# Routing of a two-layer mixture-of-experts tower: experts chosen from the residual rows' logits, comparisons in 16 bits, and a shorter right side of the map

## The chip, the core and the metric

The kernel is one program on one core of a Trainium2 chip. The metric is the device time of one execution in microseconds (us), here the median of several runs. TensorE (PE) does the matrix products, its weight loads are shown as PEld; VectorE (DVE), ScalarE (ACT), GpSimd (POOL) and SyncE (SP) are the other engines, and 16 DMA engines move data.

## The reference, cut to what matters

Four images of 256 tokens give 1024 rows of 192 numbers (T = 8 blocks of 128 rows). A tokenizer is followed by two layers of attention and a feed-forward network of eight experts. Layer 0 sends each row to one expert, layer 1 to two. Only routing is touched here:

```python
# layer 0
logits = xt @ Ws + bs
probs = softmax(logits); routes = argmax(probs); prob_max = max(probs)
out = expert[routes](xt) * prob_max
# layer 1 (flat = layernorm(h))
probs = softmax(flat @ router_w.T)
topk_probs, topk_idx = top_k(probs, 2)
importance = probs.sum(axis=0)
running = 1 + 0.1 * (importance - 1) + 0.01
balanced = topk_probs / running[topk_idx]; balanced /= balanced.sum()
out = sum over the two of expert[topk_idx](flat) * balanced
```

Every row passes a layer normalisation, `(x - m) / sqrt(v + eps)`, ahead of each attention and each feed-forward network.

## The kernel before, in words

Each engine has its own list of instructions, written out by hand, and the lists meet at semaphores. `settle()` makes VectorE wait for its own earlier results. The order of the program is: tokenizer, spiking attention, `route(0)`, `mlp(0)`, linear attention over eight blocks, `route(1)`, `mlp(1)`, output.

`route(k)` makes the tables by which rows reach experts. Rows are sorted into tiles of 128 rows of one expert each: 15 tiles in layer 0 and 23 in layer 1 (`NT0`, `NT1`). On VectorE it finds the best expert of each row (`argmax_first`, two times in layer 1) from logits of 128x8x8 and gives a 16-bit one-hot to TensorE (`oh_ready`); TensorE counts ranks with triangular and all-one matrices (`rank_done`); VectorE turns them into a slot number for each row, splits it into the tile (`slot[:, 2]`, a multiple of 128) and the place in the tile (`slot[:, 1]`). The map is then inverted by matmuls: the left side `ohr` is a one-hot of the place (128x128 for each of 8 or 16 columns of rows), the right side `AB` has three parts of one column per tile each: number of the row's block, number in the block, and whether a slot is taken. TensorE sums 8 or 16 such products (`inv_done`), and VectorE reads from the sum `gid`, the row that each slot gathers, and `did`, the row that each slot's output goes to. `texpi` holds the expert of each tile. The name in a profile row is that of the memory: `AB` and `jmap` lie in `hT`.

`gid` releases GpSimd (`map_ready`), which gathers 128 rows per tile from memory (`xg`). `texpi` releases SyncE, which loads the first-layer weights of the tile's expert (`w_space<-in_w1a` or `in_w1b`): the first tile's at once, the second's only when the first gathered rows have landed (`rows0`). TensorE transposes the gathered tile, multiplies by the first-layer weights (`up`), ScalarE applies the activation, TensorE multiplies by the second-layer weights (`down`).

TensorE has `filler` matmuls (`ps<-ones`, 512 columns) where it would wait: 18 behind the last attention block and 10 at the head of `route(1)`, 16 between ranks and map, and others behind the map.

Between the attention of layer 1 and `route(1)` stand for each block t: VectorE's `out_stats` (norm 3, of the attention's output), GpSimd's `root(3, t)` (the power -1/2), VectorE's `next_stats` (adds the block to the residual row `H_all[:, t]`, whose last eight columns are the logits that the residual row would give, then mean and variance of norm 4), GpSimd's `root(4, t)` and `norm_out(t)`, which writes the normalised row and its logits to `xn_all`. SyncE stores each block to `xn_rows` for the gathers. For the last block VectorE normalises the eight logits itself (L2055) and GpSimd the 192 numbers.

## Time and profile before

| | |
|---|---|
| median of 3 runs | 330.36 us (330.11 to 331.26) |
| the profiled execution | 329.89 us, its span 328.0 us |
| granted TensorE clock, mean | 0.978 |
| PE busy | 294.6 us, 90% of the span |
| PEld busy | 237.8 us, 73% |
| DVE busy | 194.1 us, 59% |
| ACT busy | 140.1 us, 43% |
| POOL busy | 138.3 us, 42% |
| chain that ended last, by engine | PE 64%, DVE 19%, DMA 9%, issue 4%, ACT 2%, POOL 1% |

The busy share of TensorE contains its fillers, so it says little of how close the kernel is to TensorE's limit. The chain that ended last says which engine was waited for: VectorE holds 19% of it although it is busy for only 59% of the time. `route(0)` lies at about 80 to 88 us of the span, `route(1)` at about 228 to 240 us.

### The profile page before, as it was taken

Reading aid. Unit: us, or ns where it says so; the run is one execution under the profiler, and the core shown is the slowest. Engines: PE = TensorE matmul, PEld = TensorE weight load, DVE = VectorE, ACT = ScalarE, POOL = GpSimd, SP = SyncE. Lnnn points to the kernel's source line nnn. Section 1 sums busy time; section 2 is a strip of 40 time slices with the busy share of each in tenths; the row PEclk is TensorE's granted clock in tenths of the full one; section 3 lists DMA queues with packets and bytes.
Section 4 is the critical chain, followed back from the end, with each engine's and each line's share of the span. In section 5 each row is a group of like instructions: output and inputs, shape, how many; then the busy total and the mean of one; then the engine's idle time right before and its main releaser. Section 6 shows DMA issues by size and latency. Waiting matters only on the chain.

```text
span 328.0 us, 9233 instructions
## 1 busy us (share of the span) xinstructions
PE 294.6 (90%) x3404; PEld 237.8 (73%) x3404; DVE 194.1 (59%) x596; ACT 140.1 (43%) x324; POOL 138.3 (42%) x159
## 2 busy tenths in 40 slices
PE   8899898988989999999988999998769999999920
PEld 3884555676469999999877777774338899999920
DVE  6992545483834544442546888776847556555516
ACT  3232444543728666667343335440024445445500
POOL 4771100040283644322032566865054666765320
PEclk9999999999999999999999999999799999999985
DMA  6744999011179666620300000000038676777127
GB/s 184 143 115 148 419 402 329 0 44 54 36 236 290 209 194 184 194 85 26 99 0 2 4 23 14 13 15 29 9 103 276 215 205 173 212 209 200 38 82 241
DMA packets 23624, 44.72 MB, mean 136 GB/s; under 512 B 4980, under 2 KB 14328, under 8 KB 23592
## 3 DMA queue, kind: packets, MB, share of 16 engines
q1 hardware_dynamic: 16504, 34.27, 32.8%
q0 software_dynamic: 4160, 7.72, 8.7%
q10 hardware_dynamic: 2928, 2.29, 2.4%
q8 instruction: 21, 0.34, 0.4%
q14 instruction: 11, 0.09, 0.1%
HBM read 37.59 MB, written 6.69 MB: 135 GB/s over the span
## 4 chain that ended last, share of the span: by engine, by line
PE 64%; DVE 19%; DMA 9%; issue 4%; ACT 2%; POOL 1%; SPq 1%; DVEq 0%; POOLq 0%
PE ps L703 60%; PE ps L706 4%; DMA y_rows<-ys,did 2%; DMA xg<-xn_rows,gid 2%; DMA w2a<-in_low 2%; DVE w_space L1976 1%; DMA w_space<-in_w1a 1%; DMA w2a<-y_rows 1%; DVE stats L1610 1%; DVE ohr L1786 1%; DVE w_space L1530 1%; DVE w2a L1524 1%; DVE w_space L1973 1%; DVE mv L1612 1%; DVE H L2010 1%
## 5 line engine op out<-in xcount | busy, mean ns | idle before, releaser
L703 PE MATMUL ps<-xgT,w_space 64*128 64x128 f32 x1092 | 69.8, 276 | 1.5 <-DMA w_space<-in_w1a 0.8
L703 PEld LDWEIGHTS ps<-xgT,w_space 64*128 64x128 f32 x1092 | 65.0, 188 | 5.5 <-issue 2.9
L703 PE MATMUL ps<-w_space,hT 64*128 64x192 f32 x728 | 67.5, 329 | 0.5 <-DVE ys L1884 0.5
L703 PEld LDWEIGHTS ps<-w_space,hT 64*128 64x128 f32 x728 | 58.8, 188 | 0.9 <-issue 0.6
L635 POOL DMA_INDIRECT y_rows<-ys,did x36 | 36.3, 1010 | 51.9 <-DVE ys L1884 51.9
L626 POOL DMA_INDIRECT xg<-xn_rows,gid x38 | 36.9, 971 | 38.3 <-DVE did L1813 24.8
L703 PE MATMUL ps<-ones 128*128 128x512 bf16 x152 | 40.4, 411 | 1.2 <-DVE ones L1501 1.2
L602 POOL TENSOR_TENSOR rstd<-var_eps,mhalf 128x1 f32<-128x1 f32 (+1 forms) x28 | 16.6, 592 | 53.6 <-DVE var_eps L1616 53.4
L1867 DVE COPY xgT<-ps 128x256 f32<-128x256 f32 x38 | 16.1, 424 | 30.7 <-PE ps L706 24.8
L1385 ACT ACTIVATE w_space<-w2b 128x768 f32 x23 | 19.4, 844 | 28.5 <-PE ps L703 20.3
L1372 ACT ACTIVATE hT<-ps,b1a 128x128 f32<-128x128 f32 x90 | 24.9, 378 | 10.8 <-PE ps L703 10.8
L703 PEld LDWEIGHTS ps<-ones 128*128 128x128 bf16 x152 | 15.3, 106 | 19.2 <-issue 6.5
L703 PE MATMUL ps<-region 32*128 32x256 f32 (+5 forms) x216 | 22.7, 323 | 0.8 <-issue 0.6
L1878 DVE TENSOR_TENSOR ys<-ps,b2a 128x192 f32<-128x192 f32 x15 | 5.4, 357 | 27.3 <-PE ps L703 25.2
L1377 ACT ACTIVATE hT<-ps 128x512 f32<-128x512 f32 x23 | 13.7, 597 | 17.5 <-PE ps L703 17.5
L703 PEld LDWEIGHTS ps<-region 32*128 32x128 f32 (+4 forms) x216 | 16.9, 157 | 5.4 <-issue 3.8
L1385 ACT ACTIVATE w_space<-w2a 128x1152 f32 x15 | 17.6, 1171 | 7.3 <-PE ps L703 6.0
L1450 ACT ACTIVATE region<-ps,cst 128x256 f32<-128x256 f32 x16 | 6.7, 470 | 29.5 <-PE ps L703 29.5
L703 PE MATMUL ps<-xT,wqk 64*128 64x128 f32 x240 | 18.1, 279 | 1.2 <-DVE H L1994 0.9
L703 PEld LDWEIGHTS ps<-xT,wqk 64*128 64x128 f32 x240 | 16.6, 188 | 3.1 <-issue 3.1
L703 PE MATMUL ps<-region,xT 64*128 64x288 f32 x96 | 13.8, 420 | 1.8 <-ACT xT L1283 1.8
L1882 DVE COPY ys<-ps 128x192 f32<-128x192 f32 x23 | 8.2, 358 | 11.7 <-PE ps L703 9.6
(231 smaller groups left out, 468.6 us busy)
## 6 DMA issues: line engine op xcount, KB each, us to landing
w_space<-in_w1b SPq DMA_DIRECT2D x23, 384.0 KB
w_space<-in_w1a SPq DMA_DIRECT2D x15, 576.0 KB, 4.0
w2a<-in_w2a SPq DMA_DIRECT2D x8, 576.0 KB, 7.6
w2b<-in_w2b SPq DMA_DIRECT2D x8, 384.0 KB, 12.7
xn_rows<-xn SPq DMA_DIRECT2D x16, 96.0 KB, 1.6
region<-bn_rows ACTq DMA_DIRECT2D x2, 384.0 KB
b2a<-in_b2a SPq DMA_DIRECT2D x1, 768.0 KB, 13.2
y_rows<-ys SPq DMA_DIRECT2D x1, 768.0 KB, 11.4
```

Source lines behind the costliest of these rows:

```text
L602: nc.gpsimd.tensor_tensor(rstd[:, norm, first:first + n], var_eps[:, norm, first:first + n], mhalf[:, first:first + n], ALU.pow).then_inc( ...
L626: pool.indirect_dma_start(out=xg[:, s % XB, :], out_offset=None, in_=xn_rows[k], in_offset=bass.IndirectOffsetOnAxis(gid[k][:, s:s + 1], 0 ...
L635: pool.indirect_dma_start(out=y_rows[k], out_offset=bass.IndirectOffsetOnAxis(did[k][:, j:j + 1], 0), in_=ys[:, j % 2, :], in_offset=None) ...
L703: return nc.tensor.matmul(o, l, r, start=start, stop=stop)
L706: return nc.tensor.transpose(o, i, idn)
L1372: last = act.activation(hT[:, b, f, :], bank(2 + 2 * b + f // (F // P // 2), P, P, f % (F // P // 2) * P), fn, bias=b1a[:, bass.ds(e * (F ...
L1377: act.activation(hT[:, b, 0:F // P, :].rearrange("p (h c) n -> p h (c n)", h=2), ps[:, 2 + 2 * b:4 + 2 * b, 0:W], fn).then_inc(m["act"], 1)
L1385: act.activation(w2s[:, b, 0:C * D], w2[:, :, :, :].rearrange("p e f d -> p (e f d)")[:, bass.ds(e * (C * D), C * D)], ACT.Copy)
L1450: act.activation(qm[:, u, :, e, :], q, ACT.Silu, scale=cst[:, C_HEAD2 + e:C_HEAD2 + e + 1])
L1867: v.tensor_copy(xgT[:, b, 0:2, :].rearrange("p c (h n) -> p c h n", h=2), tokens)
L1878: v.tensor_tensor(ys[:, b, :], bank(bk, P, D), b2a[:, bass.ds(e * D, D)], ALU.add).then_inc(half_summed, 1)
L1882: v.tensor_copy(ys[:, b, :], bank(bk, P, D)).then_inc(half_summed, 1)
```

## The change

- **Selection in layer 1.** `route(1)` chooses both experts from `H_all[:, :, D:XW]`, the logits of the residual rows. It no longer waits for the normalised rows, and VectorE's own normalisation of the last block's logits is gone. The last block's mean and variance of norm 4 are taken after the one-hot has been given to TensorE. The softmax still needs normalised logits; their maximum and the subtraction now stand behind the one-hots of the place, behind a wait for `xn_last`, 8.
- **Comparisons in 16 bits.** Three tables `iota16` (128x512), `J16` (128x368) and `tok16` are made once, behind `pick(5)`; slots are copied to `slot16`. The comparisons have 16-bit operands throughout, and the index of the row is now innermost, with step one. TensorE therefore reads `ohr` with a step of four elements and `AB` with a step of 8 or 16.
- **Two parts of the right side.** The number in the block is stored with 128 added, so a slot is free where the sum is below 128; the third part isn't multiplied any more (30 or 46 columns in place of 45 or 69).
- **Order behind the map.** `gid` is made ahead of the last steps of `texpi`. In layer 0 the comparison `jmap` stands ahead of the wait for the map, in layer 1 behind `gid`.
- **GpSimd's order at the end of the attention.** `root(3, 7)` stands ahead of `norm_out(6)`.
- Two early buffers (`t1`, `t2`) move to `hT` to make room.

```diff
@@ -120,7 +120,7 @@
     row = (t % HALF) * TOKENS + (t // HALF) * P
     for k in range(2):
         c[:, C_TOK + k * T:C_TOK + (k + 1) * T] = (k * ROWS + row[None, :]) // P
-        c[:, C_TOK + (2 + k) * T:C_TOK + (3 + k) * T] = p[:, None]
+        c[:, C_TOK + (2 + k) * T:C_TOK + (3 + k) * T] = P + p[:, None]
     c[:, C_ROW:C_ROW + NT1] = 2 * ROWS + np.arange(NT1) * P + p[:, None]
...
+        t1, t2 = (hT[0:DH, u].rearrange("p c n -> p (c n)")[:, 0:512] for u in range(2))
         short = hT[0:DH].rearrange("p u c n -> p u (c n)")[:, :, 0:4 * P]
 
-        AB = hT[:, 0].rearrange("p c n -> p (c n)")[:, 0:2 * T * 3 * NT1 // 2].bitcast(BF16).rearrange("p (i a j) -> p i a j", i=2 * T, a=3)
+        AB_all = hT[:, 0].rearrange("p c n -> p (c n)")[:, 0:2 * T * 3 * NT1 // 2].bitcast(BF16)
+        iota16 = sb("iota16", [P, P, 4], BF16)
+        J16 = sb("J16", [P, NT1, 2 * T], BF16)
+        tok16 = sb("tok16", [P, 2 * T], BF16)
+        slot16 = sb("slot16", [P, 2, 2 * T], BF16)
         jmap = hT[:, 1].rearrange("p c n -> p (c n)")[:, 0:NT1 * (E - 1)].rearrange("p (j e) -> p j e", j=NT1)
         ohr_all = sb("ohr", [P, T * P])
-        ohr = ohr_all[:, :].bitcast(BF16).rearrange("p (i n) -> p i n", n=P)
+        ohr = ohr_all[:, :].bitcast(BF16).rearrange("p (q n i) -> p q n i", n=P, i=4)
+
+        def maps(k):
+
+            n, nt = T * (k + 1), (NT0, NT1)[k]
+            return AB_all[:, 0:3 * n * nt].rearrange("p (a j i) -> p a j i", a=3, j=nt)
...
             def norm_out(t):
 
-                root(4, t, 1, t + 1)
                 pool.wait_ge(rstd_ready[4], t + 1)
-                n = XW if t < T - 1 else D
-                nc.gpsimd.tensor_scalar(xn_all[:, t, 0:n], H_all[:, t, 0:n], mv[:, 4, t, 0:1], rstd[:, 4, t:t + 1],
+                nc.gpsimd.tensor_scalar(xn_all[:, t, :], H_all[:, t, :], mv[:, 4, t, 0:1], rstd[:, 4, t:t + 1],
                                         ALU.subtract, ALU.mult).then_inc(xn_last, 1)
...
@@ -684,7 +690,7 @@
             norm_in(2)
             pool.wait_ge(router_ready, 2)
             for t in range(T + 1):
-                if t >= 1:
+                if 1 <= t < T:
                     root(3, t - 1, 1, t)
                 if HALF <= t + 1 < T:
                     queries_decayed(t + 1)
@@ -693,7 +699,13 @@
                 if t < T:
                     residual(t)
                 if t >= 1:
+                    root(4, t - 1, 1, t)
+                if 1 <= t < T - 1:
                     norm_out(t - 1)
+                if t == T - 1:
+                    root(3, T - 1, 1, T)
+                    norm_out(t - 1)
+            norm_out(T - 1)
             mlp(1)
 
...
-                    last = mm(bank(6, P, 3 * nt), ohr[:, i, :], AB[:, i, :, 0:nt], i == 0, i == n - 1)
+                    last = mm(bank(6, P, 2 * nt), ohr[:, i // 4, :, i % 4],
+                              maps(k)[:, 0:2, :, i].rearrange("p a j -> p (a j)"), i == 0, i == n - 1)
                 last.then_inc(inv_done, 1)
                 if k == 0:
                     pe.wait_ge(lw_in, 144)
@@ -1586,6 +1599,9 @@
                 v.tensor_tensor(wqkv[half], wqkv[half], spread(inv[half, h * QKV:(h + 1) * QKV], 1, [D2, 3, QKV]), ALU.mult
                                 ).then_inc(bnw_ready, 1)
             pick(5)
+            v.tensor_copy(iota16[:, :, :], spread(cst[:, C_IOTA:C_IOTA + P], 2, [P, P, 4]))
+            v.tensor_copy(J16[:, :, :], spread(cst[:, C_J:C_J + NT1], 2, [P, NT1, 2 * T]))
+            did_(v.tensor_scalar(tok16[:], cst[:, C_TOK:C_TOK + 2 * T], -1.0, None, ALU.add))
 
             def output_weights(part):
...
                 K = k + 1
                 n = K * T
+
+                def texp_early():
+
+                    did_(v.tensor_tensor(jmap[:, 0:nt, :],
+                                         cst[:, C_J128:C_J128 + nt * (E - 1)].rearrange("p (j e) -> p j e", j=nt),
+                                         spread(cnt[:, 2, 0:E - 1], 1, [P, nt, E - 1]), ALU.is_ge))
+                    settle()
+
                 if k == 0:
                     dve.wait_ge(logit_done, 1)
-                else:
-                    dve.wait_ge(xn_last, T - 1)
-                src = bank(2, P, T * E).rearrange("p (t e) -> p t e", t=T) if k == 0 else xn_all[:, :, D:XW]
+                src = bank(2, P, T * E).rearrange("p (t e) -> p t e", t=T) if k == 0 else H_all[:, :, D:XW]
                 if k == 0:
                     dve.wait_ge(rw_in, 48)
                     did_(v.tensor_tensor(lg[:], src, spread(bsr[:], 1, [P, T, E]), ALU.add))
@@ -1747,8 +1769,10 @@
                     argmax_first(ohs[:], tops[:, 1], spread(sm[:, 4, :], 2, [P, T, E]))
                     v.tensor_tensor(oh16[:].rearrange("p (t e) -> p t e", t=T), tops[:, 0], tops[:, 1], ALU.add
                                     ).then_inc(oh_ready, 1)
-
-                v.tensor_tensor(lg[:], src, spread(sm[:, 1, :], 2, [P, T, E]), ALU.subtract).then_inc(shift_ready, 1)
+                    norm_stats(4, H[:, T - 1, :], T - 1)
+                    norm_var(4, T - 1)
+                else:
+                    v.tensor_tensor(lg[:], src, spread(sm[:, 1, :], 2, [P, T, E]), ALU.subtract).then_inc(shift_ready, 1)
 
                 dve.wait_ge(rank_done, k + 1)
                 did_(v.tensor_scalar(cnti[:, 0, :], bank(4, P, E), float(P - 1), None, ALU.add))
@@ -1773,28 +1797,29 @@
                 did_(v.tensor_scalar(slot[:, 2, 0:n], slot[:, 0, 0:n], -P, None, ALU.bitwise_and))
                 did_(v.tensor_scalar(slot[:, 1, 0:n], slot[:, 0, 0:n], P - 1, None, ALU.bitwise_and))
                 settle()
-                did_(v.tensor_tensor(AB[:, 0:n, 2, 0:nt], spread(cst[:, C_J:C_J + nt], 1, [P, n, nt]),
-                                     spread(slot[:, 2, 0:n], 2, [P, n, nt]), ALU.is_equal))
-                settle()
-                did_(v.tensor_tensor(AB[:, 0:n, 0, 0:nt], AB[:, 0:n, 2, 0:nt],
-                                     spread(cst[:, C_TOK:C_TOK + n], 2, [P, n, nt]), ALU.mult))
-                did_(v.tensor_tensor(AB[:, 0:n, 1, 0:nt], AB[:, 0:n, 2, 0:nt],
-                                     spread(cst[:, C_TOK + 2 * T:C_TOK + 2 * T + n], 2, [P, n, nt]), ALU.mult))
+                did_(v.tensor_copy(slot16[:, :, 0:n], slot[:, 1:3, 0:n]))
+                settle()
+                AB = maps(k)
+                did_(v.tensor_tensor(AB[:, 2], J16[:, 0:nt, 0:n], spread(slot16[:, 1, 0:n], 1, [P, nt, n]), ALU.is_equal))
+                settle()
+                did_(v.tensor_tensor(AB[:, 0], AB[:, 2], spread(tok16[:, 0:n], 1, [P, nt, n]), ALU.mult))
+                did_(v.tensor_scalar(AB[:, 1], AB[:, 2], cst[:, C_TOK + 2 * T:C_TOK + 2 * T + 1], None, ALU.mult))
                 settle()
 
                 for i in range(0, n, 4):
-                    v.tensor_tensor(ohr[:, i:i + 4, :], spread(cst[:, C_IOTA:C_IOTA + P], 1, [P, 4, P]),
-                                    spread(slot[:, 1, i:i + 4], 2, [P, 4, P]), ALU.is_equal).then_inc(ohr_ready, 1)
-                did_(v.tensor_tensor(jmap[:, 0:nt, :],
-                                     cst[:, C_J128:C_J128 + nt * (E - 1)].rearrange("p (j e) -> p j e", j=nt),
-                                     spread(cnt[:, 2, 0:E - 1], 1, [P, nt, E - 1]), ALU.is_ge))
-                settle()
-                did_(v.tensor_reduce(texp[:, 0:nt], jmap[:, 0:nt, :], AX, ALU.add))
-                settle()
-                v.tensor_copy(texpi[k][:, 0:nt], texp[:, 0:nt]).then_inc(texp_ready, 1)
+                    v.tensor_tensor(ohr[:, i // 4], iota16[:, :, :], spread(slot16[:, 0, i:i + 4], 1, [P, P, 4]), ALU.is_equal
+                                    ).then_inc(ohr_ready, 1)
+                if k == 1:
+                    dve.wait_ge(xn_last, T)
+                    did_(v.tensor_reduce(sm[:, 1, :], xn_all[:, :, D:XW], AX, ALU.max))
+                    settle()
+                    v.tensor_tensor(lg[:], xn_all[:, :, D:XW], spread(sm[:, 1, :], 2, [P, T, E]), ALU.subtract
+                                    ).then_inc(shift_ready, 1)
+                else:
+                    texp_early()
                 dve.wait_ge(inv_done, k + 1)
 
-                high, low, taken_slot = (bank(6, P, nt, a * nt) for a in range(3))
+                high, low = (bank(6, P, nt, a * nt) for a in range(2))
                 did_(v.tensor_copy(dmp[:, 0, 0:nt], low))
                 settle()
                 number = v.scalar_tensor_tensor(gid[k][:, 0:nt], high, float(P), dmp[:, 0, 0:nt], ALU.mult, ALU.add)
@@ -1805,10 +1830,14 @@
                     settle()
                     v.tensor_scalar(gid[k][:, 0:nt], gid[k][:, 0:nt], ROWS - 1, None, ALU.bitwise_and
                                     ).then_inc(map_ready, 1)
+                    texp_early()
+                did_(v.tensor_reduce(texp[:, 0:nt], jmap[:, 0:nt, :], AX, ALU.add))
+                settle()
+                v.tensor_copy(texpi[k][:, 0:nt], texp[:, 0:nt]).then_inc(texp_ready, 1)
+                did_(v.scalar_tensor_tensor(dmp[:, 1, 0:nt], dmp[:, 0, 0:nt], float(P), cst[:, C_ROW:C_ROW + nt],
+                                            ALU.is_lt, ALU.mult))
+                settle()
                 did_(v.scalar_tensor_tensor(dmp[:, 0, 0:nt], high, float(P), dmp[:, 0, 0:nt], ALU.mult, ALU.add))
-                did_(v.tensor_scalar(dmp[:, 1, 0:nt], taken_slot, -1.0, 1.0, ALU.mult, ALU.add))
-                settle()
-                did_(v.tensor_tensor(dmp[:, 1, 0:nt], dmp[:, 1, 0:nt], cst[:, C_ROW:C_ROW + nt], ALU.mult))
                 settle()
                 v.tensor_tensor(did[k][:, 0:nt], dmp[:, 1, 0:nt], dmp[:, 0, 0:nt], ALU.add).then_inc(map_ready, 1)
 
...
                 settle()
-                norm_stats(4, H[:, t, :], t)
-                norm_var(4, t)
+                if t < T - 1:
+                    norm_stats(4, H[:, t, :], t)
+                    norm_var(4, t)
 
             from_memory(0)
             from_memory(1)
@@ -2051,11 +2081,6 @@
                     state_copy(t + 1)
             out_stats(T - 1)
             next_stats(T - 1)
-            dve.wait_ge(rstd_ready[4], T)
-            did_(v.tensor_scalar(xn_all[:, T - 1, D:XW], H_all[:, T - 1, D:XW], mv[:, 4, T - 1, 0:1], rstd[:, 4, T - 1:T],
-                                 ALU.subtract, ALU.mult))
-            settle()
-
             route(1)
```

VectorE at the end of the attention and in the selection of layer 1. `H` is the residual rows, `xn` the normalised ones, `tops` and `oh` the one-hots. Before:

```order
L2010 SCALAR_TENSOR_TENSOR H<-w_space,rstd,H 128x200
L1610 BN_STATS stats<-H 128x6
L1612 BN_AGGR mv<-stats 128x2
L1616 TENSOR_SCALAR var_eps<-mv 128x1
L2055 TENSOR_SCALAR xn<-H,mv,rstd 128x8
L1738 TENSOR_REDUCE sm<-xn 128x8
L1711 TENSOR_TENSOR tops<-xn,sm 128x64
...
L1748 TENSOR_TENSOR oh<-tops 128x64
L1751 TENSOR_TENSOR lg<-xn,sm 128x64
L1754 TENSOR_SCALAR cnti<-ps 128x8
```

and now:

```order
L2039 SCALAR_TENSOR_TENSOR H<-w_space,rstd,H 128x200
L1760 TENSOR_REDUCE sm<-H 128x8
L1727 TENSOR_TENSOR tops<-H,sm 128x64
...
L1770 TENSOR_TENSOR oh<-tops 128x64
L1626 BN_STATS stats<-H 128x6
L1628 BN_AGGR mv<-stats 128x2
L1632 TENSOR_SCALAR var_eps<-mv 128x1
L1778 TENSOR_SCALAR cnti<-ps 128x8
```

The statistics moved from ahead of the selection to behind the one-hot, and the instruction that read GpSimd's root is gone.

VectorE in layer 1 from the slots to the row numbers. `hT<-cst,slot` and `hT<-J,slot` are comparisons for `AB`, `ohr` the one-hots of the place, `gid` the row numbers, `texpi` the tiles' experts. Before:

```order
L1774 TENSOR_SCALAR slot<-slot 128x16
L1776 TENSOR_TENSOR hT<-cst,slot 128x16x23
L1779 TENSOR_TENSOR hT<-hT,cst 128x16x23
L1781 TENSOR_TENSOR hT<-hT,cst 128x16x23
L1786 TENSOR_TENSOR ohr<-cst,slot 128x512 x4
L1788 TENSOR_TENSOR hT<-cst,cnt 128x161
L1792 TENSOR_REDUCE texp<-hT 128x23
L1794 CAST texpi<-texp 128x23
L1798 COPY dmp<-ps 128x23
L1800 SCALAR_TENSOR_TENSOR gid<-ps,dmp 128x23
L1806 TENSOR_SCALAR gid<-gid 128x23
```

and now:

```order
L1800 CAST slot<-slot 128x32
L1803 TENSOR_TENSOR hT<-J,slot 128x368
L1805 TENSOR_TENSOR hT<-hT,tok 128x368
L1806 TENSOR_SCALAR hT<-hT,cst 128x368
L1810 TENSOR_TENSOR ohr<-iota,slot 128x512 x4
L1814 TENSOR_REDUCE sm<-xn 128x8
L1816 TENSOR_TENSOR lg<-xn,sm 128x64
L1823 COPY dmp<-ps 128x23
L1825 SCALAR_TENSOR_TENSOR gid<-ps,dmp 128x23
L1831 TENSOR_SCALAR gid<-gid 128x23
L1747 TENSOR_TENSOR hT<-cst,cnt 128x161
L1836 CAST texpi<-texp 128x23
```

One cast came in, the softmax's two steps stand behind the one-hots, and the experts of the tiles come behind the row numbers.

GpSimd at the end of the attention: `rstd` is a root, `xn<-H` a normalisation, `H<-H,lnw` the residual addition. Before:

```order
L665 TENSOR_TENSOR H<-H,lnw 128x200
L602 TENSOR_TENSOR rstd<-var_eps,mhalf 128x1
L672 TENSOR_SCALAR xn<-H,mv,rstd 128x200
L602 TENSOR_TENSOR rstd<-var_eps,mhalf 128x1 x2
L672 TENSOR_SCALAR xn<-H,mv,rstd 128x192
```

and now:

```order
L673 TENSOR_TENSOR H<-H,lnw 128x200
L610 TENSOR_TENSOR rstd<-var_eps,mhalf 128x1 x2
L678 TENSOR_SCALAR xn<-H,mv,rstd 128x200
L610 TENSOR_TENSOR rstd<-var_eps,mhalf 128x1
L678 TENSOR_SCALAR xn<-H,mv,rstd 128x200
```

The root of norm 3 of the last block moved ahead of the normalisation of the block before.

## Rows read from the trace of the kernel before

**Rows 1.** Chain that ended last, layer 0's start: start us, us, what.
```profile
88.06 4.00 DMA xg<-xn_rows,gid
92.82 4.38 DMA w_space<-in_w1a
97.34 2.28 PE ps L703 x36
```

**Rows 2.** The same chain, layer 1's start.
```profile
240.02 3.47 DMA xg<-xn_rows,gid
243.49 0.14 issue
243.62 0.36 PE ps L706 x4
```

**Rows 3.** Timeline of VectorE, layer 1: start us, us, engine, line, what.
```profile
223.74 0.15 DVE L1616 TENSOR_SCALAR var_eps<-mv 128x1 f32<-128x1 f32 x1
225.63 0.43 DVE L2010 SCALAR_TENSOR_TENSOR H<-w_space,rstd,H 128x200 f32<-128x200 f32 x1 [1.41 <-POOL rstd L602]
227.85 0.22 DVE L1738 TENSOR_REDUCE sm<-xn 128x8 f32<-128x64 f32 x1
230.68 0.22 DVE L1748 TENSOR_TENSOR oh<-tops 128x64 bf16<-128x64 f32 x1
231.56 0.17 DVE L1754 TENSOR_SCALAR cnti<-ps 128x8 int32<-128x8 f32 x1 [0.53 <-PE ps L703]
233.80 0.54 DVE L1776 TENSOR_TENSOR hT<-cst,slot 128x368 bf16<-128x368 f32 x1
...
235.41 2.50 DVE L1786 TENSOR_TENSOR ohr<-cst,slot 128x512 bf16<-128x512 f32 x4
238.54 0.18 DVE L1794 CAST texpi<-texp 128x23 int32<-128x23 f32 x1
239.05 0.18 DVE L1806 TENSOR_SCALAR gid<-gid 128x23 int32<-128x23 int32 x1
```

**Rows 4.** Timeline of GpSimd, end of the attention.
```profile
223.94 1.04 POOL L672 TENSOR_SCALAR xn<-H,mv,rstd 128x200 f32<-128x200 f32 x1
224.94 0.56 POOL L602 TENSOR_TENSOR rstd<-var_eps,mhalf 128x1 f32<-128x1 f32 x1
```

**Rows 5.** Timeline of TensorE, layer 1.
```profile
222.92 6.21 PE L703 MATMUL ps<-ones 128*128 128x512 bf16 x28
230.96 0.20 PE L703 MATMUL ps<-oh,tri 128*128 128x64 bf16 x1 [1.83 <-DVE oh L1748]
...
231.38 5.23 PE L703 MATMUL ps<-ones 128*128 128x512 bf16 x16
```

**Rows 6.** Window: stretch, us, busy us by engine, PEclk, DMA, GB/s.
```profile
232.00:233.00 1.00, 1.00 (x3) 0.30 (x2) 0.90 (x4) 0.00 (x0) 0.00 (x0) 0.50 0.00 0
```

**Rows 7.** Timeline of all engines, layer 0.
```profile
81.91 3.62 PE L703 MATMUL ps<-ones 128*128 128x512 bf16 x16
84.19 0.28 DVE L1776 TENSOR_TENSOR hT<-cst,slot 128x120 bf16<-128x120 f32 x1
85.02 1.29 DVE L1786 TENSOR_TENSOR ohr<-cst,slot 128x512 bf16<-128x512 f32 x2
86.37 0.27 PE L703 MATMUL ps<-hT,ohr 128*128 128x45 bf16 x4 [0.33 <-DVE ohr L1786]
87.11 0.17 DVE L1800 SCALAR_TENSOR_TENSOR gid<-ps,dmp 128x15 int32<-128x15 f32 x1
88.02 10.27 SPq L554 DMA_DIRECT2D w_space<-in_w1a  x4
```

**Rows 8.** Timeline of SyncE's queue, layer 1.
```profile
239.46 6.22 SPq L554 DMA_DIRECT2D w_space<-in_w1b  x3
```

**Rows 9.** Groups by shape: line, engine, what, xcount, busy us, mean ns.
```profile
L1786 DVE TENSOR_TENSOR ohr<-cst,slot 128x512 bf16<-128x512 f32 x6 | 3.8, 686 | 0.1
L1517 DVE TENSOR_SCALAR w2b<-w2a 128x512 bf16<-128x512 bf16 x12 | 3.8, 369 | 0.4 <-ACT w2a L1241 0.4
L706 PEld LDWEIGHTS ps<-cst,xn 128*96 128x96 f32 x16 | 1.7, 137 | 1.9 <-issue 1.9
L706 PEld LDWEIGHTS ps<-cst,w_space 128*96 128x96 f32 x8 | 1.0, 168 | 0.0
```

**Rows 10.** The gathers' line: time from issue to landing, 38 gathers.
```profile
DMA to landing us min/median/max: 2.6/3.5/4.9
```

**Rows 11.** Timeline of VectorE, tokenizer.
```profile
33.67 0.62 DVE L1635 BATCH_NORM_STATS2 stats<-H 128x6 f32<-128x192 f32 x2 [5.53 <-ACT H L1276]
```

4 lines of the change are left out of this document (1 added, 3 removed).

## The prediction

> **What bounds the kernel now.** I read the granted clock and the busy shares first, then the chain that ended last in order of time, then the timelines of the two places where that chain leaves TensorE in the code that changes. The reader is to see that the two experts' stages run on TensorE without a gap once they have started, so that the kernel's length is set by when they start. Both starts look alike: VectorE makes the row numbers, GpSimd's first gather follows (4.00 us in layer 0 with the next weights behind it, 3.47 us in layer 1), then TensorE [rows 1, 2]. What comes ahead of the row numbers is a chain of VectorE and partly TensorE, and each microsecond taken out of it is a microsecond of the kernel, as long as nothing else is late next.
>
> In layer 1 the chain begins with the last block's residual addition at 225.63, which waited 1.41 us for GpSimd's root. From there to the selection pass 2.22 us (227.85), the selection takes 2.83 (one-hot at 230.68), ranks and slots come until 233.80, the three steps of the right side until 235.41, the four one-hots of the place until 237.91, and the row numbers are out of the step at 239.05 [rows 3]. In layer 0 the same pieces are 84.19, 85.02 and 87.11 [rows 7]. Neither wait is TensorE's work: it has only fillers there, and in layer 1 they end at 222.92 + 6.21 = 229.13, then it idles 1.83 us [rows 5].
>
> **The change, layer 1, up to the ranks.** The variance of norm 3 is ready at 223.74 + 0.15 = 223.89 [rows 3], but the root starts at 224.94, behind a normalisation of 1.04 us [rows 4]. Put ahead of it, the root starts 0.97 earlier, and so does the addition, at 224.66. Behind the addition (0.43 and 0.03 to the next) the selection now starts at once: 0.46 in place of 2.22. It starts at 225.12, and the one-hot at 227.95, 2.73 earlier. Here is what is late next: TensorE is in its fillers until 229.13, and these hang on nothing that moves. So the ranks start at 229.13 and not 230.96: of 2.73 us, 1.83 are gained and 0.90 are left lying.
>
> What moved behind the one-hot costs nothing: the three statistics steps fit into the 2.22 us together with a root of 0.56, a wait and a step on VectorE, so they take at most 1.4 and are done by 229.4, while VectorE's next step can start at 229.13 + 0.60 = 229.73 (231.56 − 230.96 [rows 3, 5]). GpSimd's last root and normalisation (0.56 + 1.04 [rows 4], ending at about 231.2) are wanted by the softmax steps at 234.6 and, through a store, by the gather at 236.4. Behind them on GpSimd stand only the gathers. The late `norm_out(6)` has nothing behind it that is sooner.
>
> **Layer 1, from ranks to row numbers.** From 229.73 the unchanged steps take 2.24 (233.80 − 231.56): 231.97. The cast of the slots adds one short step, 0.20: 232.17. Now the comparisons. No row of before has a two-operand step of VectorE with 16-bit operands throughout. With two f32 operands 128x512 takes 0.686; a one-operand 16-bit step of that shape takes 0.369 [rows 9]. These are my two bounds; I take 0.42, close to the second, as the data type is what the two rows differ in most. From 0.22 for 64 elements [rows 3] and 0.686 for 512, an f32 step is 0.154 + 1.04 ns per element, so 0.42 means half of the part per element, and 368 elements fall from 0.54 to 0.35. The Trainium skill, "VectorE: DVE Perf Modes", section "The perf-mode tier table (the rule you actually need)", has tensor_tensor at twice its rate when all is 16-bit with step one; by that rule the sum is the same, and by it the old `AB` steps, 16-bit but with an f32 second operand, had to run at the full price, as rows 3 show for the first of them.
>
> The three steps of the right side took 235.41 − 233.80 = 1.61; less 3 × 0.19 that is 1.04: the first one-hot starts at 233.21. The four one-hots took 2.50 = 3 pitches of 0.605 + 0.686; now 3 × 0.34 + 0.42: the last ends at 234.65. TensorE starts 0.06 later and needs 0.27 for four matmuls of 45 columns [rows 7], here 46: 234.98. The fillers between ended by then (16 × 0.222 from 229.55, at 233.1). The copy and the two steps up to the last one of `gid` start within 0.45. It starts at 235.43 and not 239.05: 3.62 us gained. The softmax's two steps (0.25 each) lie between the last one-hot and TensorE's end and are hidden; uncovered they would cost 0.3.
>
> **Layer 0.** 84.19 + 0.20 for the cast; three steps took 0.83, each of 120 elements now 0.07 shorter: one-hots from 85.02, as before. The last ends at 85.02 + 0.34 + 0.42 = 85.78, TensorE (fillers until 81.91 + 3.62 = 85.53) ends at 86.11, `gid` starts at 86.34 in place of 87.11 [rows 7]: 0.77 gained. The three tables cost about 1.5 us at 28 us, where VectorE idles for 5.53 us [rows 11]: nothing.
>
> **What is given back.** (1) In layer 1 the first weights were issued 0.56 ahead of the gather (239.46 and 240.02 [rows 2, 8]). Now two steps of 161 elements and a cast follow `gid`: weights at 237.16, gather at 235.43 + 0.97 = 236.40. They travel at the same time, as in layer 0, where the two are 0.04 apart and the gather takes 0.53 longer [rows 1, 2, 7]. The layer 1 tile has two thirds of the columns: +0.35. Bounds are the fastest and the slowest gather, 2.6 and 4.9 [rows 10]. In layer 0 both were already together: 0. (2) TensorE reads its operands with a step. Bound below: nothing. Near row: transposes whose f32 weights are read with a step of four need 168 ns per load against 137 [rows 9]. Only the last group of four is exposed: 0.05 in each layer, 0.10.
>
> The Trainium skill, "SBUF — State Buffer", section "Door 1: The DMA port swizzle (why `[64,N]` ≈ `[32,N]`)", speaks against the change here: a step past 16 bytes leaves each access on a line of its own and pays. `AB`'s step in layer 1 is 32 bytes. With 46 columns, even a doubled read of 46 columns adds some 20 ns to each matmul, and the sum moves by under 0.1. No row of before has such a step.
>
> **Sum.** 0.77 + 3.62 − 0.35 − 0.10 = 3.94 us. The profiled execution goes from 329.89 to 325.95; the median shown, 330.36, is 0.47 above it: **326.4 us**. Later stages move with their start: each transfer there is issued by a step that moves too.
>
> **Rivals.**
> - *The 16-bit steps don't get cheaper.* All of them at f32 price: layer 1 has the one-hots from 231.97 + 0.20 + 1.61 = 233.78, the last ends at 236.28, `gid` at 237.06: 1.99. Layer 0: 0.04. With the same givebacks, without the second, 1.68: 328.7. For it: all `AB` steps wrote 16 bits at full price; against: the 16-bit row of 0.369.
> - *The first weights are late next.* They move by only 2.30 in layer 1 (239.46 to 237.16) and by 0.1 in layer 0, since `texpi` is now made behind `gid`. If TensorE's first products wait for them, these are the gains: 2.30 + 0.1 − 0.1 = 2.3, 328.1. Against: before, TensorE waited for the gather.
> - *Gather and weights collide fully.* 4.9 us in both layers: 1.43 in place of 0.35, and 0.90: gain 1.96, 328.4.
> - *TensorE's clock falls all the same.* Before, it idled 1.83 us and then had the 1.2 GHz level (0.50 at 232 to 233 [rows 6]), so that 16 fillers took 5.23 us [rows 5]. Now it comes to the ranks without idling. If the clock fell anyway, the fillers would end at 234.78, 16 matmuls at 0.07 each at 235.9, 0.9 later than above: 327.3.
> - *The stepped reads stall TensorE: slower.* The 24 map matmuls follow each other at 0.07 because loads run beside matmuls. If a stepped load had to stand alone, each would take 0.14 + 0.20 = 0.34 (a load of rows 9 and a lone matmul of rows 5). Layer 1's map would end at 233.69 + 16 × 0.34 = 239.13 and `gid` start at 239.58; layer 0's at 88.5. With the collision that is 2.25 us more than before: 332.6. It decides from 0.25 us per matmul, where the gain is nothing. For it: 168 against 137 ns; against: that is a quarter, not three times.
>
> **How the numbers follow.** Forecast 0.62 (own range 325.0 to 327.3), clock 0.05, late weights 0.08, collision 0.09, 16 bits without effect 0.08, stalled reads 0.04, and 0.04 for a gain that is eaten by parts of these together and leaves no change. The low end has 16-bit steps at 0.369 (0.3 less), no stepped-read cost (0.1) and a gather of 2.6 (another 1.0); the high end takes in the case of f32 prices, 328.7. The bound of no change is 0.3%, 1.0 us: faster below 329.4. Faster 0.92, same 0.04, slower 0.04.
>
> **What would show it.** Right: no wait of the last addition for a root behind a normalisation; TensorE's fillers running into the ranks with no gap and the clock at 1.00 up to the map; 128x512 one-hots at 0.42; `gid` 3.6 earlier against the end of the attention's last block; the gather in layer 1 at 3.8 from issue. Wrong: one-hots at 0.68; the first product of a stage waiting for its weights; map matmuls far apart while their one-hots are ready; or a gain that is there at the gather and gone at the end.

## The result, and the profile after

The changed kernel takes 329.16 us (median of 10 runs, 327.54 to 331.19), the kernel before in the same session 330.49 (10 runs, 329.84 to 331.26). The ratio is 0.995 with an interval of 0.9925 to 0.9974: 1.3 us faster, where 3.9 were forecast. The profiled execution took 329.14 us, its span 327.3, with a mean granted clock of 0.981. A second measurement of the same program (e1 below) gave 329.34 and 0.9959 (0.9937 to 0.9982).

| | before | after |
|---|---|---|
| profiled execution, span | 329.89, 328.0 us | 329.14, 327.3 us |
| granted TensorE clock, mean | 0.978 | 0.981 |
| PE busy | 294.6 us, 90% | 293.9 us, 90% |
| DVE busy | 194.1 us, 59% | 193.4 us, 59% |
| chain, share of PE | 64% | 70% |
| chain, share of DVE | 19% | 14% |
| chain, share of DMA | 9% | 9% |

VectorE lost 5 points of the chain, so its work did leave the path. TensorE took 6 points, so more of its own work, fillers included, stands there now. The chain of the changed kernel at the two starts (start us, us, what), against rows 1 and 2:

```profile
89.36 4.63 DMA xg<-xn_rows,gid
...
94.75 4.42 DMA w_space<-in_w1a
...
238.64 4.43 DMA xg<-xn_rows,gid
243.81 3.40 DMA w_space<-in_w1b
```

Both first gathers are longer (4.00 to 4.63, 3.47 to 4.43), layer 0's is issued 1.30 *later* than before, and in layer 1 a wait for second weights has come into the chain.

**Layer 0.** Timeline of TensorE of the changed kernel (start us, us, engine, line, what, idle before and releaser), to be read beside rows 7:

```profile
81.91 0.20 PE L715 MATMUL ps<-oh,tri 128*128 128x64 bf16 x1 [0.73 <-DVE oh L1735]
...
82.33 5.30 PE L715 MATMUL ps<-ones 128*128 128x512 bf16 x16
87.47 0.62 PE L715 MATMUL ps<-hT,ohr 128*128 128x30 bf16 x8
```

and its windows (stretch, us, busy us of PE, PEld, DVE, ACT, POOL, PEclk, DMA share, GB/s):

```profile
82.00:84.00 2.00, 2.00 (x21) 0.97 (x22) 1.54 (x7) 1.72 (x7) 0.00 (x0) 0.61 0.00 0
84.00:86.00 2.00, 2.00 (x7) 0.72 (x6) 1.79 (x10) 2.00 (x9) 0.00 (x0) 0.54 0.00 0
```

The 16 fillers between ranks and map took 3.62 us before and 5.30 now: the granted clock was 0.61 and 0.54, so at the 1.2 GHz level for most of the time from 82 to 86 us. In this execution TensorE had idled 0.73 us ahead of the ranks. It had done so before too (0.72), where the clock stayed at 1.00. VectorE's timeline shows who was late:

```profile
85.50 0.76 DVE L1810 TENSOR_TENSOR ohr<-iota,slot 128x512 bf16<-128x512 bf16 x2
...
88.20 0.17 DVE L1823 COPY dmp<-ps 128x15 f32<-128x15 f32 x1 [1.76 <-PE ps L715]
88.41 0.17 DVE L1825 SCALAR_TENSOR_TENSOR gid<-ps,dmp 128x15 int32<-128x15 f32 x1
```

The one-hots of the place were ready at 85.50 + 0.76 = 86.26, but the map could not start until the fillers ended, and VectorE then waited 1.76 us for TensorE. The row numbers came at 88.41 and not at 87.11 [rows 7].

**Layer 1.** VectorE's timeline, against rows 3:

```profile
226.66 0.58 DVE L2039 SCALAR_TENSOR_TENSOR H<-w_space,rstd,H 128x200 f32<-128x200 f32 x1 [0.42 <-POOL rstd L610]
227.27 0.22 DVE L1760 TENSOR_REDUCE sm<-H 128x8 f32<-128x64 f32 x1
...
230.10 0.23 DVE L1770 TENSOR_TENSOR oh<-tops 128x64 bf16<-128x64 f32 x1
...
231.56 0.17 DVE L1778 TENSOR_SCALAR cnti<-ps 128x8 int32<-128x8 f32 x1 [0.56 <-PE ps L715]
...
235.15 1.43 DVE L1810 TENSOR_TENSOR ohr<-iota,slot 128x512 bf16<-128x512 bf16 x4
...
237.24 0.18 DVE L1823 COPY dmp<-ps 128x23 f32<-128x23 f32 x1 [0.27 <-PE ps L715]
...
237.67 0.18 DVE L1831 TENSOR_SCALAR gid<-gid 128x23 int32<-128x23 int32 x1
...
238.47 0.18 DVE L1836 CAST texpi<-texp 128x23 int32<-128x23 f32 x1
```

The last addition waits 0.42 us for a root and not 1.41, the selection starts right behind it, the four one-hots take 1.43 and not 2.50. TensorE's timeline, against rows 5:

```profile
224.93 6.21 PE L715 MATMUL ps<-ones 128*128 128x512 bf16 x28
230.97 0.19 PE L715 MATMUL ps<-oh,tri 128*128 128x64 bf16 x1
...
231.38 3.61 PE L715 MATMUL ps<-ones 128*128 128x512 bf16 x16
235.63 1.57 PE L715 MATMUL ps<-hT,ohr 128*128 128x46 bf16 x16 [0.64 <-DVE ohr L1810]
...
243.21 0.34 PE L718 MATMUL ps<-cst,xg 64*128 64x64 f32 x4 [1.37 <-DMA xg<-xn_rows,gid]
...
244.87 0.94 PE L715 MATMUL ps<-xgT,w_space 64*128 64x128 f32 x12 [0.35 <-DVE xgT L1898]
...
247.35 1.61 PE L715 MATMUL ps<-xgT,w_space 64*128 64x128 f32 x24 [0.69 <-DMA w_space<-in_w1b]
```

The fillers run into the ranks with no idle time, and the 16 behind them take 3.61 us at full clock, not 5.23. From the start of the fillers behind the attention (222.92 before, 224.93 now) the last step of `gid` is 12.74 us away and was 16.13: 3.39 gained. But all of it sits behind a start that is 2.01 later, 1.97 of it from layer 0's start (the 36 products of rows 1 at 97.34 now begin at 99.31).

The account of the profiled execution, up to TensorE's last products (308.35 before, 307.60 now): +0.41 ahead of routing (where the change has nothing to do), +0.89 until layer 0's row numbers, +0.63 its gather, +0.08 until the end of the attention, −3.39, +0.96 for layer 1's gather, and −0.33 behind it. The sum is −0.75.

### The profile page after: what moved, and what is told of

Read it like the earlier page. It is cut to its first block, busy times and chain, and to the rows that moved or that the text cites. A ratio compares the mean times of both kernels' runs of the same rounds, so it can differ in the third digit from the quotient of the medians.

```text
span 327.3 us, 9236 instructions
## 1 busy us (share of the span) xinstructions
PE 293.9 (90%) x3404; PEld 238.3 (73%) x3404; DVE 193.4 (59%) x599; ACT 140.1 (43%) x324; POOL 138.9 (42%) x159
## 4 chain that ended last, share of the span: by engine, by line
PE 70%; DVE 14%; DMA 9%; issue 3%; ACT 2%; SPq 1%; ACTq 0%; POOL 0%; DVEq 0%; POOLq 0%
PE ps L715 66%; PE ps L718 4%; DMA xg<-xn_rows,gid 3%; DMA w2a<-y_rows 2%; DMA w2a<-in_low 1%; DVE w_space L2005 1%; DMA w_space<-in_w1a 1%; DMA w_space<-in_w1b 1%; DVE stats L1626 1%; DVE w2b L1530 1%; DVE w_space L1543 1%; DVE w2a L1537 1%; DVE w_space L2002 1%; DMA y_rows<-ys,did 1%; DVE stats L1698 1%
## 5 line engine op out<-in xcount | busy, mean ns | idle before, releaser
L715 PE MATMUL ps<-ones 128*128 128x512 bf16 x152 | 39.5, 403 | 1.2 <-DVE ones L1514 1.2
L715 PE MATMUL ps<-w2a,w2b 128*128 128x192 bf16 x144 | 12.7, 246 | 2.8 <-DVE w_space L1543 2.1
```

The costliest lines, as they stand in the source:

```text
L715: return nc.tensor.matmul(o, l, r, start=start, stop=stop)
```

## The experiments

Theory A: the new order sends the first weights behind the gather and not ahead of it, and the gather pays for it. Theory B: TensorE's clock falls to its lower level in part of the executions, and the fillers that this stretches now stand on the path. Rival C: the part of the change that was to shorten VectorE's chain is worth less than priced. The sessions ran on different chips, and the kernel before differs between them by up to 1.1 us, so each run is compared with the kernel before of its own session. All ratios are to that kernel. e1 to e4 share one (before: 330.55, 25 runs), e5 to e8 one (329.93, 17 runs), e9 and e10 one (331.06, 17 runs).

**e1: the changed kernel, unaltered.**

> The changed kernel once more, unaltered. In its first profile the 16 fillers between ranks and map of layer 0 took 5.30 us at a clock of 0.57, where the kernel before took 3.62 us at 1.00, and this cost 1.66 us of the gain. Theory A (the fall of the clock in layer 0 is chance, an execution has it or not): another execution has these fillers at 3.6 us, gid of layer 0 starts 0.8 us ahead of the kernel before, and the executions scatter over 3 us as before (327.5 to 331.2). Theory B (the change causes it): 5.3 us again. Both expect the first gathers at 4.4 to 4.7 us from issue to landing, 0.6 and 1.0 us longer than before.

329.34 us (12 runs, 327.63 to 331.29). Its profiled execution shows a fall of the clock in layer 0 again, and one more in layer 1. Windows of e1:

```profile
80.00:82.00 2.00, 2.00 (x8) 0.81 (x7) 1.24 (x6) 0.60 (x1) 0.00 (x0) 0.53 0.00 0
...
244.00:245.00 1.00, 0.85 (x4) 0.37 (x4) 0.39 (x2) 0.00 (x0) 0.56 (x1) 0.50 0.45 100
245.00:246.00 1.00, 1.00 (x12) 1.00 (x12) 0.00 (x0) 0.00 (x0) 0.00 (x0) 0.50 0.91 326
...
247.00:248.00 1.00, 1.00 (x16) 0.88 (x14) 0.92 (x4) 0.25 (x1) 0.74 (x1) 0.81 0.56 206
```

and its TensorE timeline:

```profile
80.40 1.87 PE L715 MATMUL ps<-ones 128*128 128x512 bf16 x4
...
82.66 4.04 PE L715 MATMUL ps<-ones 128*128 128x512 bf16 x16
...
243.00 0.34 PE L718 MATMUL ps<-cst,xg 64*128 64x64 f32 x4 [1.90 <-DMA xg<-xn_rows,gid]
...
244.66 1.65 PE L715 MATMUL ps<-xgT,w_space 64*128 64x128 f32 x12 [0.15 <-issue]
```

In layer 0 this fall is not the first one over again. It came *ahead* of the ranks: the four fillers before them took 1.87 us (1.02 in the first profile) and ran into the ranks, so that TensorE did not idle there. It was cheaper too. From the start of the last logits products to `gid` are 9.16 us in the first profile (79.25 to 88.41), 8.11 in e1 (79.36 to 87.47) and 7.78 in e3 below, which has no fall: a fall cost 1.38 us there and 0.33 here. The profiles of e8 and e10 have e1's kind, at 8.12 us both.

In layer 1 the gather took 4.97 us from issue, TensorE idled 1.90 us for it, and the clock then was at its lower level for *real* products: 12 took 1.65 us and not 0.94. In this profile the longer gather cost twice, by itself and by the clock behind it. In those of after, e3 and e7, where TensorE idled 1.37, 1.42 and 1.61 us for it, the clock stayed at 1.00.

**e2: the experts of the tiles ahead of the map.** `texpi` is finished before VectorE waits for the map, in both layers, as it was in the kernel before. The softmax's two steps of layer 1 go behind `did`. All else is the changed kernel.

```diff
-                if k == 1:
-                    dve.wait_ge(xn_last, T)
...
-                else:
-                    texp_early()
+                texp_early()
+                did_(v.tensor_reduce(texp[:, 0:nt], jmap[:, 0:nt, :], AX, ALU.add))
+                settle()
+                v.tensor_copy(texpi[k][:, 0:nt], texp[:, 0:nt]).then_inc(texp_ready, 1)
                 dve.wait_ge(inv_done, k + 1)
```

> The changed kernel with the tiles' experts (texpi) made ahead of the wait for the map in both layers, as in the kernel before, and the softmax's two steps of layer 1 behind the map. Theory A (first weights and first gather collide because texpi comes behind gid): in layer 1 the gather lands 3.5 us from its issue and not 4.4, and in layer 0 4.0 and not 4.6, gid starts 0.1 to 0.3 us later; 1.0 to 1.5 us faster than the changed kernel. Theory B (the gather is slower for another reason, its own row order or the state of the queues): gathers stay at 4.4 and 4.6 us and the kernel is 0.2 us slower.

326.38 us (6 runs, 325.14 to 327.27), ratio 0.9873 (0.9846 to 0.9899): 2.96 less than e1, 4.2 less than before. All instructions of the change are still there; only their order behind the one-hots differs. Its chain:

```profile
88.47 3.98 DMA xg<-xn_rows,gid
...
237.28 3.85 DMA xg<-xn_rows,gid
```

and, in its timeline, the issues of the weights:

```profile
88.42 0.36 SPq L562 DMA_DIRECT2D w_space<-in_w1a  x1
...
236.71 11.21 SPq L562 DMA_DIRECT2D w_space<-in_w1b  x5
```

The weights are issued 0.05 and 0.57 ahead of the gather; in the changed kernel they are 0.62 and 0.75 behind it (89.98 and 239.39). The gathers are 0.65 and 0.58 shorter. That is theory A. The softmax's steps, which moved too, are not what is gained: from the start of the fillers behind the attention to `gid` of layer 1 are 12.79 us, and 12.74 in the changed kernel. The granted clock was 1.00 from 80 to 84 us, so part of the 2.96 is theory B's.

**e3: a longer filler ahead of the ranks of layer 0.** One number of the changed kernel, so that TensorE isn't idle for 0.73 us there.

```diff
-                filler((4, 10)[k], 7)
+                filler((7, 10)[k], 7)
```

> The changed kernel with 7 instead of 4 fillers at the head of the routing of layer 0, so that TensorE doesn't idle for 0.73 us ahead of the ranks. Theory A (that idle time lets the clock fall): the 16 fillers behind the ranks take 3.6 us in the profile, gid of layer 0 comes 1.7 us earlier than in the first profile of the changed kernel, and the scatter of the executions shrinks; median 0.5 to 1.5 us lower. Theory B (idle time of 0.73 us isn't the cause): 5.3 us again or a clock that falls in some executions as before; same median as the changed kernel.

327.78 us (10 runs), ratio 0.9929 (0.9905 to 0.9952): 1.56 less than e1. Its TensorE timeline:

```profile
79.72 1.67 PE L715 MATMUL ps<-ones 128*128 128x512 bf16 x7
...
81.89 3.61 PE L715 MATMUL ps<-ones 128*128 128x512 bf16 x16
85.53 0.73 PE L715 MATMUL ps<-hT,ohr 128*128 128x30 bf16 x8
```

No idle time, no fall, and the row numbers at 86.58. The gathers stay long (4.57 and 4.49). By the medians e1 to e3 is 1.56 and e3 to e2, the order, 1.40; by the ratios they are 1.0 and 1.85. (Only e3 has the longer filler; e5 below is the step of the order alone.) That the first is the clock of layer 0 is not shown: the intervals of e1 and e3 overlap, one fall there cost 1.38 or 0.33 us in the profiles, and in e1, e8 and e10 it began before the place where e3 adds its fillers (in e8 already at 79 to 80 us). For it speaks that the mean clock was 0.976 or less in 7 of e1's 12 runs and in 1 of e3's 10.

**e4: the selection alone.** The kernel before with the first and the fifth part of the change only: layer 1's selection from `H_all`, the last statistics behind the one-hot, the softmax's steps behind the one-hots of the place, and `root(3, 7)` ahead of `norm_out(6)`.

```diff
-                else:
-                    dve.wait_ge(xn_last, T - 1)
...
-                src = bank(2, P, T * E).rearrange("p (t e) -> p t e", t=T) if k == 0 else xn_all[:, :, D:XW]
+                src = bank(2, P, T * E).rearrange("p (t e) -> p t e", t=T) if k == 0 else H_all[:, :, D:XW]
```

> The kernel before with only the selection from the residual rows' logits and GpSimd's order changed (layer 1); comparisons, three-part right side and the order of texpi and gid as before. By the prediction's terms the ranks of layer 1 start 1.83 us earlier with no gap behind the fillers and the clock stays at 1.00, gid comes 1.8 to 2.2 us earlier, the gather keeps its 3.5 us as texpi stays ahead of gid: 1.8 us faster than the kernel before. The rival: TensorE's start in layer 1 is held by something else that doesn't move (first write-back, second weights), and the end moves by under 1 us.

328.81 us (10 runs), ratio 0.995 (0.9932 to 0.9967): 1.74 less than before, where 1.83 was the term of the sum. Its TensorE timeline:

```profile
222.75 6.21 PE L707 MATMUL ps<-ones 128*128 128x512 bf16 x28
228.79 0.19 PE L707 MATMUL ps<-oh,tri 128*128 128x64 bf16 x1
```

The ranks follow the fillers without idling, as in the changed kernel. From the fillers' start the ranks come 2.00 us earlier than before and `gid` 1.49, since in this version the softmax's two steps stand uncovered ahead of `texpi`. By the medians this one part of the change is worth as much as the whole change or more (1.74 against 1.2 in the same session; the intervals overlap). From e4 to e2, which adds the 16-bit comparisons and the two parts of the right side, are another 2.43 (1.8 with the ratio of e9, the same program once more), where 0.77 + 1.79 = 2.56 was the price. So rival C explains 0.1 us, or 0.8 at most.

**e5 and e6: e2 with fillers added.** e5 is e2 with e3's number. e6 is e5 with nine fillers in place of six behind the importance sums of layer 1.

> texpi ahead of the wait (as in e2) and 7 fillers at the head of the routing of layer 0 (as in e3). Theory A (the missing gain is made of two things that add: first weights and first gather collide, and TensorE's clock falls in some executions in layer 0): against e3 this takes away the collision alone, 0.65 + 0.9 us and what a longer wait does to the clock, so 1.5 to 2 us below e3's 327.8, at 326.0, and no execution above 327.5. Theory B (e2 was as fast as it was because none of its 6 executions had the fall in layer 0): this comes out at e2's 326.4 or below it and its scatter is the same.

> e5 with 9 instead of 6 fillers between the router's sum and the first gathered rows of layer 1, so that TensorE idles 0.1 and not 0.8 us there. If the clock falls at the start of the experts of layer 1 in some executions (as in e1's profile, 1.90 us idle and then 3.2 us at 0.50), they go: median 0 to 0.4 us lower than e5. If idle time of 0.8 us there never lets it fall: same as e5, or 0.1 slower where the fillers end behind the gather.

326.53 us (6 runs), ratio 0.9873 (0.9832 to 0.9913), and 326.79 (6 runs), 0.989 (0.9849 to 0.9931). Against e3, which differs from e5 by the order alone, the ratio falls by 0.0056, 1.85 us. The 326.0 expected of e5 did not come, nor e6's small gain: against e2 nothing is gained. By their mean clocks, 0.980 to 0.985, e2's runs had hardly a fall that fillers could have prevented.

**e7: the other way round, in the kernel before.** Of the whole change only the order behind the map: `gid` ahead of `texpi`, with the comparison `jmap` ahead of the wait in layer 0 and behind `gid` in layer 1. Nothing is added or taken out.

```diff
                     v.tensor_scalar(gid[k][:, 0:nt], gid[k][:, 0:nt], ROWS - 1, None, ALU.bitwise_and
                                     ).then_inc(map_ready, 1)
+                    did_(v.tensor_tensor(jmap[:, 0:nt, :],
...
+                did_(v.tensor_reduce(texp[:, 0:nt], jmap[:, 0:nt, :], AX, ALU.add))
+                settle()
+                v.tensor_copy(texpi[k][:, 0:nt], texp[:, 0:nt]).then_inc(texp_ready, 1)
```

> The kernel before with nothing changed but the order behind the map: gid ahead of texpi, jmap ahead of the wait in layer 0 and behind gid in layer 1, as in the changed kernel. Theory A (the order alone makes the collision): gathers take 4.6 us in layer 0 and 4.4 to 4.9 in layer 1 in place of 4.0 and 3.5, gid comes 0.3 and 0.7 us earlier, so the start of the experts moves by +0.3 and +0.3 us, and the kernel is 0.5 to 1.5 us slower than before. Theory B (the collision needs the shorter chain): gathers stay at 4.0 and 3.5 us and the kernel is 1 us faster.

331.24 us (12 runs) against 329.93, ratio 1.0036 (1.0012 to 1.0061): slower. Its chain:

```profile
88.19 4.70 DMA xg<-xn_rows,gid
...
240.46 4.77 DMA xg<-xn_rows,gid
```

and, in its timeline, the weights and TensorE in layer 1:

```profile
88.81 6.30 SPq L554 DMA_DIRECT2D w_space<-in_w1a  x3
...
231.70 0.20 PE L703 MATMUL ps<-oh,tri 128*128 128x64 bf16 x1 [1.83 <-DVE oh L1748]
...
232.12 3.61 PE L703 MATMUL ps<-ones 128*128 128x512 bf16 x16
...
241.21 6.21 SPq L554 DMA_DIRECT2D w_space<-in_w1b  x3
```

Weights 0.62 and 0.75 behind the gather, as in the changed kernel; gathers 0.70 and 1.30 longer than in rows 1 and 2. So theory A is shown from both sides, and no profile speaks against it. With the weights ahead the first gather took 3.88 to 4.00 us in layer 0 and 3.47 to 3.85 in layer 1 (before, e2, e4, e5, e9); with the weights behind, 4.57 to 4.77 and 4.43 to 4.97 (after, e1, e3, e7, e10).

This profile says something on the clock as well. TensorE idled 1.83 us ahead of the ranks of layer 1, exactly as in rows 5, and here the clock stayed at 1.00: 16 fillers in 3.61 us.

**e8: no first weights beside the first gather.** In the changed kernel SyncE waits for the gathered rows before it issues the first weights.

```diff
-                weights(0, 0, None)
                 sp.wait_ge(m["rows0"], 16)
+                weights(0, 0, None)
```

> The changed kernel, but SyncE loads the first tile's weights only when the first gathered rows have landed, in both layers, so that nothing travels beside the first gather. Theory A (what lengthens the gather is the first weights' transfer beside it): the gather takes 3.3 to 3.6 us in both layers, though gid is still ahead of texpi; the kernel is slower by the wait for the weights, about 4 us in each layer. Theory B (something else, such as the state of GpSimd's queue): still 4.4 to 4.9.

334.76 us (2 runs), ratio 1.013 (1.0069 to 1.0192). Its chain, and TensorE in layer 0:

```profile
87.74 3.50 DMA xg<-xn_rows,gid
...
242.88 2.98 DMA xg<-xn_rows,gid
```

```profile
98.38 1.01 PE L715 MATMUL ps<-xgT,w_space 64*128 64x128 f32 x6 [4.61 <-DMA w_space<-in_w1a]
```

Alone, a first gather takes 3.50 and 2.98 us (3.3 to 3.6 were expected). So the weights cost it 1.13 and 1.45 when they are issued behind it and 0.48 and 0.87 when ahead (e2). Not to send them costs more: TensorE idles 4.61 us for them in layer 0 and 2.66 in layer 1 (about 4 in each were expected), and behind both the clock was at 0.50 (from 97 to 103 and 251 to 253 us), which is in the 334.76 too.

**e9: e2 once more.**

> The same program as e2_texp_first, once more. If the collision of the first gather with the first weights is what the changed kernel lost, it comes out where it did: 326.4 (326.0 to 326.9), both first gathers at 3.6 to 4.0 us from issue. If e2 only had luck with TensorE's clock, its L0 fillers should show the fall of the other kernels in about half of the executions (16 fillers in 4.0 to 5.3 us in place of 3.6) and the median come out at 327.0 or above.

327.77 us (6 runs, 325.42 to 330.03) against 331.06, ratio 0.9896 (0.9847 to 0.9945). The profiled execution is e2's again: gathers 3.98 and 3.83, and

```profile
82.93 3.61 PE L715 MATMUL ps<-ones 128*128 128x512 bf16 x16
```

But two of the six runs took 329.91 and 330.03, with mean clocks of 0.972 and 0.971. In its other runs the mean clock lay at 0.976 to 0.985, and e2's six had 0.980 to 0.985. So the falls of the clock aren't tied to the changed kernel's order, as e2 alone had made it look; this kernel has them too. By what was expected of e9 (327.0 or above), e2's 326.38 holds luck. Both medians are below those of both kernels (12 runs together: 327.04).

**e10: fillers ahead of layer 1's first tile.** The changed kernel with 12 fillers in place of 6 behind the importance sums.

> The changed kernel with 12 fillers in place of 6 behind the importance sums of layer 1, so that TensorE is idle for 0.1 us and not 1.4 to 1.9 before the gathered rows of the first tile arrive. If what the longer gather costs beyond its own time is the clock at the head of the experts' stage of layer 1 (12 products in 1.65 us in place of 0.94, as in one profile of this program), the median falls by 0.3 to 0.7 below that of the changed kernel, to 328.5 to 328.9, and those products take 0.94 with a granted clock of 1.00. If that fall is rare or costs nothing, the median stays at 329.2 to 329.4; the fillers may then also delay the first transposes by 0.1. Layer 0 is untouched: its fall of clock (16 fillers in 4.0 to 5.3 us) and both gathers of 4.4 to 5.0 us stay.

329.26 us (12 runs) against 331.06, ratio 0.9937 (0.9908 to 0.9966). Its TensorE timeline:

```profile
83.09 4.15 PE L715 MATMUL ps<-ones 128*128 128x512 bf16 x16
...
240.00 2.75 PE L715 MATMUL ps<-ones 128*128 128x512 bf16 x12
243.35 0.34 PE L718 MATMUL ps<-cst,xg 64*128 64x64 f32 x4 [0.60 <-DMA xg<-xn_rows,gid]
...
245.01 0.94 PE L715 MATMUL ps<-xgT,w_space 64*128 64x128 f32 x12 [0.36 <-DVE xgT L1898]
```

Layer 0 has its fall (4.15 for 16), layer 1 none, with 0.60 us idle ahead of the tile. The result is unclear. The median is where it was expected if that fall costs nothing (329.2 to 329.4); against e1 the ratio is 0.0022 lower, 0.7 us, but the sessions differ and the two intervals overlap. A hint is the mean clock: 0.976 or less in 7 of e1's 12 runs, in 1 of these 12.

**What the mean clock of all runs says.** Every run has its mean granted clock, so runs of one kernel can be parted by it, roughly. In all twelve profiles the clock is also at 0.50 for the last 11 to 15 us, behind TensorE's last products, where it costs nothing; and the length of that stretch moves the mean by as much as one fall does. Profiles without a fall ahead of it have 0.981 to 0.986 (e2 to e7, e9), those with one 0.978 to 0.981 (before, after, e10), the one with two 0.971 (e1), e8 with three 0.963. Median us, with the number of runs; runs in between are left out:

| | clock 0.981 and above | 0.976 and below |
|---|---|---|
| before (59 runs of three sessions) | 330.13 (12) | 331.14 (22) |
| changed kernel (after and e1, 22 runs) | 328.41 (9) | 329.43 (11) |
| the same with e10 | 327.86 (14) | 329.66 (12) |
| e2 and e9 (12 runs) | 326.38 (8) | 329.91 (3) |

With a high clock, e2's order is 3.75 us faster than before and 1.5 to 2.0 faster than the changed kernel, with the sessions mixed. Within e1's session the runs of 0.981 and above have 328.12 (e1, 4), 327.59 (e3, 8) and 326.17 (e2, 5), so the order is 1.42 there at the same clock. Runs with a low clock are 1.0 us slower in the kernel before and 1.0 to 1.8 in the changed one; in e2's order it was 3.5 in only three runs.

## Why the prediction was wrong

Forecast were 326.4 us and a gain of 3.94; the gain is 1.3. The range, 325.0 to 328.7, didn't hold the 329.16.

**What held.** *The start of the selection.* The addition no longer waits behind a normalisation, and TensorE's fillers are late next: 1.83 forecast; by e4 the ranks come 2.00 earlier and the kernel is 1.74 faster. *The 16-bit steps.* 0.42 was taken for 128x512 and 0.35 for 128x368; the changed kernel's groups by shape (line, engine, what, count, busy us, mean ns) show

```profile
L1810 DVE TENSOR_TENSOR ohr<-iota,slot 128x512 bf16<-128x512 bf16 x6 | 2.2, 422 | 0.1
L1803 DVE TENSOR_TENSOR hT<-J,slot 128x368 bf16<-128x368 bf16 x1 | 0.4, 351 | 0.0
```

*Layer 1's chain.* From the fillers' start to `gid` 12.51 was forecast and 12.74 measured. The rivals of 16 bits without effect and of loads that stall fell.

**The step that failed: what is given back, (1).** "In layer 0 both were already together: 0" and "+0.35" in layer 1. The order of instructions had told that `gid` now stands ahead of `texpi`; rows 1, 2, 7 and 8 had the issues 0.04 and 0.56 apart with the weights *ahead*. The prediction even gave layer 1's gather at 236.40 and its weights at 237.16, and gave their order no price: I treated "at the same time" as one case and did not ask what it does which of the two is first. The change turns the order round, by 0.62 and 0.75. It costs +0.63 in layer 0 and +0.96 in layer 1 in the profiled execution (0.77 and 1.50 in e1), so 1.2 to 1.9 us net of the 0.35 already in the sum. By runs it is 1.40 by medians and 1.85 by ratios (e3 to e2), 1.85 by ratios (e3 to e5), and 1.31 the other way (e7).

Not all of the longer gather reaches the path. From the first gather's issue to the second tile's products layer 0 has 9.28 to 10.07 us with the weights ahead and 9.43 to 10.23 with them behind, a difference of the means of 0.24, since the second weights, which are issued when the rows land, took longer behind the shorter gather; layer 1 has 7.45 to 8.38 and 8.46 to 8.95, a difference of 0.94.

The rival "gather and weights collide fully" (4.9 us both times, 328.4) was this mechanism, priced at 1.98 beyond the forecast and given a chance of 0.09.

**The second failure: fillers taken as a fixed 3.62 us.** For layer 0 I wrote that TensorE, "fillers until 85.53", ends the map at 86.11. In the kernel before these fillers had 0.8 us of cover, since VectorE's one-hots ended only at 86.31. The faster comparisons took the cover away: without a fall (e3) the last one-hot is done at 85.80, the fillers at 85.50, and the map's eight matmuls follow these without a pause. A fall of the clock, which stretches them by 0.4 to 1.7 us, stands on the path almost in full: 0.33 us in e1, 1.38 in the first profile. The rival of a falling clock was priced in layer 1 alone, where the clock was low before [rows 6]. There the fillers took 3.61 for 16 as forecast. But that the idling's end is the reason is not shown: in e7 TensorE idled as before and the clock stayed at 1.00. In layer 0 a fall had no price at all. e3's longer filler gives 1.0 (ratios) to 1.56 us (medians), of which the profiles tell no more than the above; how much of the missing gain is the clock stays open.

**A third way was not thought of at all:** the clock at the head of layer 1's experts, which fell in one profile, where TensorE idled 1.90 us for the longer gather (e1). e10's 0.7 us by ratios is not clear of noise.

**Smaller ones.** (a) The stepped reads. 16 map matmuls of 46 columns take 1.57 us, 0.098 each, where four of 45 took 0.27 before, 0.068 each [rows 7]: 30 ns more for each, where 20 was the estimate. The Trainium skill, "SBUF — State Buffer", "Door 1: The DMA port swizzle (why `[64,N]` ≈ `[32,N]`)", says that each access that crosses to a new 16-byte line pays a penalty. The traces agree with it, though they can't tell its cause from that of the stepped weights. From the last one-hot to the copy are 0.66 us (236.58 to 237.24) and not 0.33, because with faster one-hots TensorE does not catch up between groups: 0.3 and not 0.05. (b) In layer 0 without a fall (e3) the filler's start to `gid` takes 4.69 and took 5.20: 0.5 gained, not 0.77, for the eight map matmuls all come behind the fillers and take 0.73. (c) The second weights are issued when the gathered rows land, take 3.40 and are now late by 0.69 [rows 1 show the same wait in layer 0]. Of e2's gain in layer 1 0.54 is given back there (from the first products to the second tile's: 2.18 us before, 2.72 in e2).

**The account.** Forecast −3.94; +0.63 and +0.61 for the two gathers; +1.61 for layer 0 up to its row numbers, 1.38 of it clock; +0.18 for layer 1's chain; +0.41 and +0.08 that lie ahead of or between the stages; −0.33 behind: −0.75, the profiled execution. It had one long fall and no second one; over the runs the change gives −1.3.

**What stays open.** Why the clock falls in some executions and not in others. It fell in layer 0 in the profiles of after, e1, e8 and e10 and in none of the other eight. In e1, e8 and e10 it fell ahead of the ranks, so the 0.73 us of idling there can't be the cause in these, and in no profile can the order behind the map be, for it comes later. Before the early falls TensorE had been in the same transposes, fillers and logits products as in the profiles without one. The mean clocks of e9 and of e7 (0.971 to 0.975 in five of twelve) say that these have falls too, in other executions. Nor was it tried which part of the gather (its descriptors, its data) waits for the weights.

## What to carry to other kernels

- When two transfers start within a microsecond of each other, write down which is issued first, before and after the change. Two that were "together anyway" are two cases: here a gather from GpSimd's queue lost another 0.6 to 1.5 us when the large load came 0.6 us behind it in place of just ahead. The cure was to put a few short steps back ahead of a wait that was there anyway.
- An engine's filler is hidden only as long as its neighbour is slower. Who makes the neighbour faster must price the filler at both levels of the clock and not at the one that the profile happened to catch.
- Look at the mean clocks of the runs before reading medians: a single profile, and even six runs, can lie on one side by luck (e2 and e9 are the same program, 1.4 us apart, 0.8 by their ratios). But see first where in the span the clock was low: here most of that time lay behind TensorE's last products.
- Compare the profiles of all runs before naming the cause of a fall of the clock. After the first profile the 0.73 us of idling looked like it; three others had the fall before it.

## What the runs showed of the hardware

- A first gather of 128 rows beside a load of first-layer weights, us from issue to landing, in layer 0 and 1: 3.50 and 2.98 without the load, 3.98 and 3.85 with it issued 0.05 and 0.57 ahead, 4.70 and 4.77 with it 0.62 and 0.75 behind (e8, e2, e7). It is the *later* load that hurts more.
- The granted clock can be at 0.50 or at 1.00 at the same place of the same program. Behind 0.73 us of idling it fell to 0.50 in one profile (after) and stayed at 1.00 behind 0.72 or 0.73 in five (before, e2, e4, e7, e9). In e1, e8 and e10 it fell ahead of the ranks, between 79 and 81 us, and the idle times of TensorE that their timelines show from 70 us on are 0.25 to 0.84 us, as in the other profiles. Behind 1.83 us it was at 0.50 in one (before) and at 1.00 in another (e7). Behind 1.90 us it was 0.50 for real products, 12 in 1.65 us (e1).
- VectorE's 16-bit compare with both operands at step one, one of them repeated along a middle dimension, ran at 422 ns for 512 elements per lane and 351 for 368; with an f32 operand 512 took 686 [rows 9] and 368 took 543.
